# Attention-output loads in two halves, with queue and order changes over three stages

### What does this kernel compute?

```python
sr, si = enc(er...), enc(ei...)           # linear, layernorm, GELU, linear: (B, 4, 512), real and imaginary
ar = q_r k_r + q_i k_i;  ai = q_i k_r - q_r k_i        # per head, over the 4 states of a row
w = softmax(sqrt(ar**2 + ai**2 + 1e-8) / 8)
attn_r, attn_i = (w v_r) @ Wo_r.T + bo_r, (w v_i) @ Wo_i.T + bo_i
R = einsum('bnd,ned->bne', attn_r, int_Wr) - einsum('bnd,ned->bne', attn_i, int_Wi)
I = einsum('bnd,ned->bne', attn_r, int_Wi) + einsum('bnd,ned->bne', attn_i, int_Wr)
f = cos(arctan2(I_i R_j - R_i I_j, R_i R_j + I_i I_j)) * strength
sup_r, sup_i = sum over j of f R_j, f I_j, both divided by their joint norm
mr, mi = sup_r @ meas_Mr.T - sup_i @ meas_Mi.T, sup_r @ meas_Mi.T + sup_i @ meas_Mr.T
out = gelu(layernorm(sqrt(mr**2 + mi**2) @ post_W.T + post_b) * post_g + post_be)
```

### Which lines change?

It moves work between engines and queues and alters orders; the arithmetic is the same. A step's attention outputs are loaded in a real and an imaginary half, each with a semaphore that is awaited at the half's first projection, and a half's load waits only for the previous step's projections of that half. GpSimd takes the low parts of the next chunk's weights over from VectorE, and the loads of the interaction rows over from SyncE. The first state's transposes come ahead of the projections instead of among them. At the end of the interact stage the last two measurement transposes come two product groups later, and loads and states change order. In the measure stage the norm's matmuls are spread among the measurement's, the next tile's weighting comes ahead of its products, and the sum of squares comes ahead of the gains.

The diff, with little context:

```diff
@@ -536,16 +536,16 @@
         self.out = self.q[:].rearrange("p s r g t -> p (s r g t)").rearrange("p (r k s t) -> p r k s t", r=RI, k=KD, s=2)
-        self.s_stored, self.s_int, self.s_oin = sem("oT_stored"), sem("int_in"), sem("out_in_ready")
+        self.s_stored, self.s_int = sem("oT_stored"), sem("int_in")
+        self.s_oin = [sem(f"out_in_ready_{ri}") for ri in range(RI)]
         self.s_af, self.s_wlo = sem("attn_filled"), sem("wo_turn_lo")
-    def load_out(self, pool, o_dram, s):
+    def load_out(self, pool, o_dram, s, ri):
         n, q = s // NQ, s % NQ
-        for ri in range(RI):
-            for hh in range(HC):
-                src = o_dram[q, ri * HD:(ri + 1) * HD, n * HC + hh, 1:KD + 1]
-                pool.dma_start(self.out[hh * HD:(hh + 1) * HD, ri].rearrange("p c s t -> p c (s t)"), src).then_inc(self.s_oin, 16)
+        for hh in range(HC):
+            src = o_dram[q, ri * HD:(ri + 1) * HD, n * HC + hh, 1:KD + 1]
+            pool.dma_start(self.out[hh * HD:(hh + 1) * HD, ri].rearrange("p c s t -> p c (s t)"), src).then_inc(self.s_oin[ri], 16)
@@ -675,6 +675,8 @@
             sp.wait_ge(s_wtf, len(WJ))
+            for ri in range(RI):
+                sp.wait_ge(seam.s_oin[ri], 16 * HC)
             for ri, src in enumerate((int_r, int_i)):
@@ -691,22 +693,34 @@
                 nc.gpsimd.memset(f32(v[:]), 0.0)
-            with pool.Fori(0, KD) as c:
+            def step(it):
+                expand(it)
+                pool.wait_ge(freed["dve"], done(j_k + N - 1, it, "dve"))
+                for s in range(2):
+                    nc.gpsimd.tensor_tensor(k_[s][:, :, NKI_, :], const.zero[:].unsqueeze(2).to_broadcast([P, G, P]),
+                                            f32(k_[s][:, :, KI_, :]), ALU.subtract).then_inc(s_nki, 1)
+            def next_weights_lo(c):
+                pool.wait_ge(freed["dve"], done(j_o - 1, (c - 1) * NQ + NQ - 1, "dve"))
+                for i, (ri, n) in enumerate(VJ):
+                    pool.wait_ge(s_fhi, c * len(VJ) + i + 1)
+                    nc.gpsimd.tensor_tensor(fold[1][:, ri, n], fold_in[:, i % SLOTS], f32(fold[0][:, ri, n]),
+                                            ALU.subtract).then_inc(s_flo, 1)
+            with pool.Fori(0, KD - 1) as c:
                 with pool.Fori(0, NQ) as q:
-                    it = c * NQ + q
-                    expand(it)
-
-                    pool.wait_ge(freed["dve"], done(j_k + N - 1, it, "dve"))
-                    for s in range(2):
-                        nc.gpsimd.tensor_tensor(k_[s][:, :, NKI_, :], const.zero[:].unsqueeze(2).to_broadcast([P, G, P]),
-                                                f32(k_[s][:, :, KI_, :]), ALU.subtract).then_inc(s_nki, 1)
+                    step(c * NQ + q)
+                next_weights_lo(c + 1)
+            with pool.Fori(0, NQ) as q:
+                step((KD - 1) * NQ + q)
             pool.wait_ge(freed["dve"], done(n_j - 1, STEPS - 1, "dve"))
             pool.wait_ge(s_out, 16 * (STEPS - NQ + 3))
-            seam.load_out(pool, o_dram, 0)
+            for ri in range(RI):
+                seam.load_out(pool, o_dram, 0, ri)
             expand(STEPS)
-            pool.wait_ge(seam.s_af, len(WJ))
-            pool.wait_ge(s_out, 16 * (STEPS - NQ + 4))
-            seam.load_out(pool, o_dram, 1)
@@ -802,7 +816,8 @@
-            pe.wait_ge(seam.s_oin, 16 * RI * HC)
+            for ri in range(RI):
+                pe.wait_ge(seam.s_oin[ri], 16 * HC)
             first_step(range(4))
@@ -984,11 +999,8 @@
                     chunk_bias(c + 1)
-                    split_weights(c + 1, range(2))
                 outputs(it * n_j + j_o, it * len(OJ), range(4))
-                if last:
-                    split_weights(c + 1, range(2, SLOTS))
                 outputs(it * n_j + j_o, it * len(OJ), range(4, len(OJ)))
@@ -996,8 +1008,6 @@
                 for j in SJ:
-                    if last and j % 4 == 2:
-                        split_weights(c + 1, range(SLOTS + j // 2 - 1, SLOTS + j // 2 + 1))
                     a0 = j % HC * G + j // HC * 2
@@ -1094,6 +1104,8 @@
         s_dif, s_sum = sem("int_differences"), sem("int_sums")
+        s_rows = sem("int_rows_in")
+        rows_in = lambda n: (s_rows, 32 * n) if n else (s_int, 32)
         s_tf, s_thi, s_tlo = sem("turn_filled"), sem("turn_hi"), sem("turn_lo")
@@ -1150,10 +1162,6 @@
         def _(sp):
-            def load_rows(n):
-                sp.dma_start(rows[:, 0], int_r[n].rearrange("(m p) d -> p m d", p=P)).then_inc(s_int, 16)
-                sp.dma_start(rows[:, 1], int_i[n].rearrange("(m p) d -> p m d", p=P)).then_inc(s_int, 16)
-
             def load_other(j):
@@ -1200,6 +1208,8 @@
                         sp.dma_start(shared.cos[:, p], cos_dram[p, 0:P]).then_inc(shared.s_cosin, 16)
+            def post_rows():
                 sp.wait_ge(s_tf, turn_0(N) + len(MJ))
@@ -1210,10 +1220,6 @@
                     store_z(s - 2, 1)
-                if q == 2 and n + 1 < N and s < STEPS:
-                    if n:
-                        sp.wait_ge(s_tf, turn_0(n + 1))
-                    load_rows(n + 1)
                 if 1 <= s <= STEPS:
@@ -1222,10 +1228,12 @@
                     first_tile_rest()
+                if s == STEPS:
+                    first_tile_cosines()
                 if 2 <= s:
...
                 if s == STEPS:
-                    first_tile_cosines()
+                    post_rows()
                 if 1 <= s <= STEPS:
@@ -1238,10 +1246,20 @@
         def _(pool):
-            pool.wait_ge(seam.s_stored, 16 * (NQ * KD + 2))
-            for s in range(2, STEPS):
-                pool.wait_ge(s_af, n_a * s)
-                seam.load_out(pool, o_dram, s)
+            def load_rows(n):
+                if n > 1:
+                    pool.wait_ge(s_tf, turn_0(n))
+                for ri, src in enumerate((int_r, int_i)):
+                    pool.dma_start(rows[:, ri], src[n].rearrange("(m p) d -> p m d", p=P)).then_inc(s_rows, 16)
+            for s in range(1, STEPS):
+                pool.wait_ge(seam.s_stored, 16 * min(NQ * (KD - 1) + s + 3, NQ * KD + 2))
+                for ri in range(RI):
+                    pool.wait_ge(s_af, n_a * (s - 1) + KD * (ri + 1))
+                    seam.load_out(pool, o_dram, s, ri)
+                if s % NQ == 2 and s // NQ < N - 1:
+                    load_rows(s // NQ + 1)
@@ -1255,7 +1273,7 @@
                 if j == 0:
-                    pe.wait_ge(s_int, 32 * (n + 1))
+                    pe.wait_ge(*rows_in(n))
                     at_least(pe, s_m, TT * NQ * n - 1)
@@ -1267,11 +1285,14 @@
                 n, q = step_of(s)
-                pe.wait_ge(s_oin, 16 * RI * HC * (s + 1))
                 if s == 1:
                     pe.wait_ge(s_ahi0, n_a)
+                    for t in range(n_t):
+                        turn_int(n, t)
                 for j, (ri, m) in enumerate(AJ):
-                    if q == 1:
+                    if m == 0:
+                        pe.wait_ge(s_oin[ri], 16 * HC * (s + 1))
+                    if q == 1 and n:
                         for t in BESIDE[j]:
@@ -1288,7 +1309,7 @@
-            def product(s, beside=()):
+            def product(s, beside={}):
                 n, q = step_of(s)
@@ -1297,6 +1318,7 @@
                     for nth, i in enumerate(Z_ORDER):
+                        g = 3 * t + nth
                         if s == STEPS - 1:
@@ -1304,15 +1326,15 @@
                         mm.then_inc(s_zf, 1)
-                        for j in beside[3 * t + nth:3 * t + nth + 1]:
-                            turn_meas(j)
+                        if g in beside:
+                            turn_meas(beside[g])
...
                 attn(s)
-                product(s - 1, range(4) if s == STEPS - 1 else ())
+                product(s - 1, {g: g for g in range(4)} if s == STEPS - 1 else {})
             turn_meas(4)
             turn_meas(5)
-            product(STEPS - 1, range(6, len(MJ)))
+            product(STEPS - 1, {2: 6, 3: 7})
@@ -1414,7 +1436,7 @@
                     if s < STEPS and q == 1:
-                        for t in BESIDE[j]:
+                        for t in BESIDE[j] if n else range(n_t) if j == 0 else ():
                             w, m = TJ[t]
@@ -1433,10 +1455,12 @@
                     first_late_inverse()
+                if 1 <= s <= STEPS:
+                    k1(s - 1, 0)
+                if s == STEPS:
                     meas_hi((6, 7))
...
                 if 1 <= s <= STEPS:
-                    k1(s - 1, 0)
                     if s == STEPS - 1:
@@ -1462,7 +1486,7 @@
             def int_differences(n):
-                dve.wait_ge(s_int, 32 * (n + 1))
+                dve.wait_ge(*rows_in(n))
                 r = rows_of_block(n)
@@ -1636,9 +1660,9 @@
             first_late_cosine()
+            state(s - 1, 0)
             meas_lo((6, 7))
             first_gains()
-            state(s - 1, 0)
             products(s - 1, 0, True)
```

(50 more changed lines are left out.)

### What did one profiled run look like?

How to read it: one execution, slowest core, us unless ns; L and a number is a source line. 1 busy time by engine, 2 the same in 40 slices (tenths; PEclk the granted TensorE clock), 3 DMA queues, 4 the chain that set the end, 5 groups by cost and what they waited for, 6 DMA issues and landing times. The chain is left out here.

```text
span 1575.9 us, 27926 instructions
## 1 busy us (share of the span) xinstructions
PE 1397.0 (89%) x10097; PEld 1289.3 (82%) x10097; DVE 1056.9 (67%) x1904; ACT 879.9 (56%) x1526; POOL 222.5 (14%) x131
## 2 busy tenths in 40 slices
PE   6899979989989998997499998998988884799887
PEld 5899869989989998997498997887887673687775
DVE  5600148888889889888342464676888755878963
ACT  3432357677767776674343455665776652655533
POOL 2500014222422242223000000000000000000000
PEclk9899999999999999998799999999999986899998
DMA  7233311132131224125456457869777846543201
GB/s 228 80 120 120 111 71 54 53 134 106 53 133 53 106 93 147 53 106 145 124 147 161 138 164 204 223 176 258 241 201 221 264 147 238 177 166 135 101 1 54
DMA packets 78467, 217.01 MB, mean 138 GB/s; under 512 B 7040, under 2 KB 13504, under 8 KB 74304
## 3 DMA queue, kind: packets, MB, share of 16 engines
q1 hardware_dynamic: 73280, 182.57, 33.4%
q0 software_dynamic: 5120, 33.56, 10.3%
HBM read 131.69 MB, written 84.41 MB: 137 GB/s over the span
## 5 line engine op out<-in xcount | busy, mean ns | idle before, releaser
L67 PE MATMUL bank<-T_then_woT_then_measT_hi,fold_then_intT_hi 128*128 x768 | 221.0, 288 | 9.3 <-DVE fold_then_intT_lo L966 5.8
L68 PE MATMUL bank<-T_then_woT_then_measT_lo,fold_then_intT_hi 128*128 x768 | 218.1, 284 | 0.0
L69 PE MATMUL bank<-T_then_woT_then_measT_hi,fold_then_intT_lo 128*128 x768 | 218.0, 284 | 0.0
L67 PE MATMUL bank<-q_then_out_parts,T_then_woT_then_measT_hi 128*128 128x256 f32 x512 | 153.3, 299 | 23.1 <-DMA q_then_out_parts<-attended 14.0
L67 PE MATMUL bank<-fold_then_intT_hi,attn_hi 128*128 128x512 f32 x384 | 154.2, 402 | 12.0 <-issue 10.1
L67 PEld LDWEIGHTS bank<-T_then_woT_then_measT_hi,fold_then_intT_hi 128*128 128x128 f32 x768 | 148.1, 193 | 13.5 <-issue 6.8
L68 PE MATMUL bank<-fold_then_intT_lo,attn_hi 128*128 128x512 f32 x384 | 152.9, 398 | 0.0
L69 PE MATMUL bank<-fold_then_intT_hi,attn_lo 128*128 128x512 f32 x384 | 152.5, 397 | 0.0
L68 PE MATMUL bank<-q_then_out_parts,T_then_woT_then_measT_hi 128*128 128x256 f32 x512 | 148.4, 290 | 0.0
L68 PEld LDWEIGHTS bank<-T_then_woT_then_measT_lo,fold_then_intT_hi 128*128 128x128 f32 x768 | 148.3, 193 | 0.0
L69 PE MATMUL bank<-q_then_out_parts,T_then_woT_then_measT_lo 128*128 128x256 f32 x512 | 148.3, 290 | 0.0
(11 more groups left out here) (252 smaller groups left out, 3711.8 us busy)
## 6 DMA issues: line engine op xcount, KB each, us to landing
attended<-oT_split SPq DMA_DIRECT2D x17, 2048.0 KB, 7.2
q_then_out_parts<-attended POOLq DMA_DIRECT2D x64, 512.0 KB, 9.4
carry<-states SPq DMA_DIRECT2D x34, 768.0 KB, 6.1
states<-z_out SPq DMA_DIRECT2D x32, 768.0 KB, 4.2
folded_weights<-fold_out SPq DMA_DIRECT2D x32, 384.0 KB, 2.3
carry<-folded_weights SPq DMA_DIRECT2D x32, 384.0 KB, 5.0
cosines_of_pairs<-cosines SPq DMA_DIRECT2D x34, 256.0 KB, 2.1
carry<-cosines_of_pairs SPq DMA_DIRECT2D x34, 256.0 KB, 3.3
```

The source lines that it names most:

```text
L67: nc.tensor.matmul(out, lh, rh, start=first, stop=False)
L68: nc.tensor.matmul(out, lh, rl, start=False, stop=False)
L69: return nc.tensor.matmul(out, ll, rh, start=False, stop=last)
```

### How fast was the old version?

| what | before |
|---|---|
| median of three timed runs | 1575.69 us (1573.33 to 1577.3) |
| the profiled execution's own time | 1577.77 us |
| its span in the trace | 1575.9 us |
| TensorE (PE) busy | 1397.0 us, 89% |
| VectorE (DVE) busy | 1056.9 us, 67% |
| ScalarE (ACT) busy | 879.9 us, 56% |
| GpSimd (POOL) busy | 222.5 us, 14% |
| DMA engines in use, software queue / hardware queue | 10.3% / 33.4% |

### What was predicted before the run?

The prediction took TensorE, busy 89% of the span, to bound the kernel. Its terms summed to 39 us, taken as 36 because gains of one engine meet the next limit, giving 1540 us, range 1524 to 1558.

### What happened to the run time?

The edit saved 0.6% of the run time.

The changed kernel took 1565.96 us (1564.16 to 1568.03), against 1575.69 us before: a ratio of 0.994, 95% interval 0.9925 to 0.9956. The profiled execution took 1566.61 us, with a span of 1564.8 us.

| stretch, us of the profiled span | before | after | difference |
|---|---|---|---|
| start to the first load of attention outputs (encode, fold, attend) | 728.8 | 714.2 | -14.6 |
| to the first evacuated product (the seam) | 72.2 | 75.0 | +2.8 |
| to the last product of magnitudes of a pair of states (interact stage) | 488.5 | 476.1 | -12.4 |
| to VectorE's first instruction of the measure stage | 33.8 | 27.0 | -6.8 |
| measure stage, to the end | 252.6 | 272.5 | +19.9 |

What follows compares the result with a forecast made beforehand.

Steps and rivals of the forecast that it cites:

- The step that failed: Measure stage, VectorE: gains and layernorm fill about 3.7 us behind the sum of squares in each of four heavy tiles, 14 us.
- The norm: Measure stage: the 16 norm records of 3.49 us, spread among wide matmuls, may give 4 us more.
- The splits: Attend stage, chunk ends: eight weight splits go from VectorE to GpSimd, about 1.4 us each there; 10 us gained.
- The feared opposite: Chunk ends: GpSimd's splits, 11 us a chunk, delay the next chunk's values, 10 us at each of three; slower's chance 0.05.
- The two halves: Interact stage: first load starts half of the projections sooner, second is needed half of them later; 8 us gained.
- a risk on their new queue: Part of the strongest way to slower, 1585 us: row loads on GpSimd's queue delay the outputs; slower's chance 0.05.
- The seam and the end of the interact stage: Entry to the interact stage and its end, taken together: 3 us gained.
- the wait of 20.8 us, which was to stay: TensorE's wait behind ScalarE's first evacuation: unchanged at 20.8 us, since that evacuation still waits for the last store.

### Why was the prediction wrong?

The forecast was 1540 us in a range of 1524 to 1558; the kernel took 1565.96 us. The direction was right, the size was not, and one stage went the other way.

**The main cause.** The changed measure stage takes 272.5 us instead of 252.6. With that stage alone put back and everything else as changed, the kernel took 1546.31 us, 1.9% less than before. So the earlier stages gained about 30 us, and the measure stage gave about two thirds of it back. Of its two edits, the new orders on VectorE and ScalarE cost the stage 4.9 us by themselves, the norm's matmuls spread among the measurement's 4.2 by themselves, and both together 20.2.

**The step that failed** is the one on VectorE's gap behind the sum of squares, about 3.7 us in each of four tiles: "now gains and layernorm fill them, 14 us". The moved work does fill the gap behind the sum of squares: VectorE's wait for ScalarE's high parts of the superposition fell from 25.7 to 5.9 us. But VectorE works in order, and the next thing it owes TensorE, the low part of the turned amplitude, now stands behind cosines, gains and layernorm. The last layer needs that low part, the next measurement follows the last layer, and the next sum of squares follows the measurement. That closes a loop: low part, last layer, measurement, sum of squares, 11 us of cosines, gains and layernorm, low part. Before, that work ran beside the measurement, and a heavy tile took 26.8 us in place of 32.9. Now VectorE idles there (31.2 us for the norm and 28.0 for the measurement, 6.5 and 11.7 before), and TensorE idles later (41.8 us for the low part, 2.5 before). The forecast counted what the move uncovered and did not ask which consumer waits behind the moved work. The orders on VectorE and ScalarE were put back together, so the runs do not say what each of them costs alone; the loop is read from the trace.

**The norm** was counted as 4 us gained by spreading its matmuls. The change from one piece to spread matmuls brought their busy time only from 20.8 to 18.4 us, and put it into the measurement, on the loop: 13.0 us in one tile against 11.2. With the new orders that costs 15.3 us in all, with the old orders 4.2. In one piece between the turning of the amplitude and the last layer, the norm had filled a time in which TensorE waits for two evacuations anyhow: with the old orders TensorE waits 20.6 us there when the norm is spread and 2.2 us when it is in one piece.

**The clock** is a small part of the loss. In one tile of the changed kernel, after an idle time of 6.65 us, the granted clock of the last layer was 0.50, that is 1.2 GHz, and the layer took 5.4 us. But the kernel before paid for this too: of its eight last layers one ran at 1.00, 2.4 GHz, in 3.1 us, and the others at 0.50 to 0.67 in 4.3 to 5.5 us, the first of them behind a wait of 7.62 us and the norm's 16 one-column matmuls. From first matmul to last, the eight took 36.2 us before and 39.3 after, so some 3 of the 19.9 us lie there. The Trainium skill's page "TensorE: Matmul & The Clock Gate" says in its Part 1 that the clock is halved when the array has lately been idle; behind these two waits the trace agrees. What lowered the clock in the other tiles was not followed up.

**The splits** on GpSimd were right in mechanism and sized too low: 10 us forecast, 14.6 measured, all of them lost again (1580.27 us) when the splits alone go back to VectorE. The forecast counted the wait of 18.1 us, which fell to 10.2, but not that TensorE's transposes behind it also run faster afterwards (31.4 us in place of 36.2). The feared opposite, a GpSimd too slow for the next chunk, did not come, although a split took 1.85 us where 1.4 had been estimated.

**The two halves** were counted at 8 us, out of TensorE's 14.0 us of waits for the attention outputs, and are worth nothing: with both loads released and awaited together again the kernel took 1562.10 us, ratio 0.9933 against 0.994, within each other's intervals. Of the 14.0 us, 5.5 stood at the very first load, and 5.1 of them are left. The others had looked like a load begun too late, but they were not what held the stage. With the interaction rows alone back on SyncE's queue they did not come back by name, and yet the kernel took 1581.54 us, ratio 1.0039, about 1% more than the changed kernel. There the rows stand ahead of the loads of earlier states, which then land after 19.2 to 19.6 us (the median of all such loads is 6.1), and VectorE waits 14.6 us for them in two waits, as before the change (15.8). The forecast named the row loads only as a risk on their new queue, and not as what held up their old one.

The Trainium skill's page "DMA: Bandwidth & Descriptors" says, under "Two DMAs through the same engine are not ordered", that the descriptors of one queue start in order but are pipelined; the late landing behind the rows agrees with that. The same page of the Trainium skill says, under "Issuing engines are not separate DMA queues", that issuing from several engines only saves issue time. The move of the rows was worth about 15.6 us (0.0099 of 1575.7), but this does not decide whether the other queue did it: GpSimd also issued the rows earlier, the third pair at 1022.8 us and not at 1057.9, and no run separates the two.

**The seam and the end of the interact stage** were counted at 3 us. The seam, from the first load to the first evacuated product, lost 2.8: the wait of 20.8 us, which was to stay, became 13.2, but 5.0 and 1.7 us of waits for VectorE's differences and sums are new, and the same 305 matmuls kept TensorE busy for 46.8 us, 42.4 before. The stretch at the end became 6.8 us shorter, but its mark moved against the work: 36 matmuls follow it, 59 before. Interact stage and end together became 19.2 us shorter, and with the rows alone put back they were 5.4 us shorter. What those 5.4 us come from was not tried.

### What carries over to other kernels?

When work is moved out of a gap on an in-order engine, follow the engine's next instruction that another engine waits for: what is moved ahead of it lengthens the loop, even if the gap is filled. A short piece of work that stands in a wait of its own engine can cost next to nothing there, and may cost its full time once it is spread into the long operation on the loop. A wait for a transfer says only that it landed late: look at what was issued ahead of it on the same queue, and at the transfers that other engines wait for, before starting it earlier.

### What did the runs show of the hardware?

The six row loads of 1 MB, three of each part, took a median of 9.4 and 11.3 us (real, imaginary) to land on GpSimd's queue, and on SyncE's 6.9 and 14.1 us before the change and 14.2 and 19.9 us with the attention outputs in halves beside them. No engine's list of waits names them; what was issued right behind them on SyncE's queue landed after 19.2 to 22.0 us, against a median of 6.1 us. GpSimd took 1.85 us for a 128 x 768 subtraction and 3.76 us for 2048 columns with broadcast operands: the estimate by width, 1.4 us, was a quarter short.
